# A graph network on one core: source blocks on half groups of 64 units, products split by halves, and one-hots shared out

### Which function is being tuned?

```python
edge_index = jnp.stack([src, dst])
x = _layernorm(x + _L0_gnn_ref(x, edge_index, edge_attr_32, ...))   # gated MLP messages, segment sum over dst
x = _layernorm(x + _L1_gnn_ref(x, edge_index, edge_weight))         # segment_sum(w * x[dst]) by src
x = _layernorm(x + _L2_gnn_ref(x, edge_index, ...))                 # two GCN convolutions, by degree
x = _layernorm(x + _L3_gnn_ref(x, edge_weight, ..., src, dst))      # segment_sum(w * x[src]) by dst, then a linear layer
# in each layer: messages = f(x[one end of the edge]); aggregated = segment_sum(messages, other end)
```

### What does the change do?

A source group now consists of two half groups of 64 units, and each half has its own source block; the list has 496 groups instead of 544, and the fill of the list in DRAM takes 166 transfers instead of 182. In the list's fold each one-hot product becomes two products over 64 rows, with two sums and two additions a group; the sums go round three pairs of banks. The one-hots of odd groups are made by GpSimd (a subtraction) and ScalarE (a square, then relu(1 - x)); VectorE makes the others. In an expansion each product becomes two over 64 columns of the one-hot, and GpSimd copies the two table blocks of a group into a buffer of four slots, from which TensorE reads them at a fixed address. The passes over destination groups keep their products. Tables of blocks grow to one entry a half group.

```diff
@@ -25,7 +25,7 @@
 UNIT = 4
 UNITS = P
 GROUP_ROWS = UNIT * UNITS
-SGROUPS = 544
+SGROUPS = 496
 FR = 16
 DR_SLOTS = 16
...
@@ -200,7 +199,9 @@
         SRT = blank[0:4 * UNIT, 128:256].bitcast(u8).rearrange("p (q e) -> p q e", q=4)
         OHB = [Zf[:, k * 512:(k + 1) * 512].bitcast(u8) for k in range(3)] + [Hf[:, 0:512].bitcast(u8)]
         HOT = [S[:, 0:UNIT, :], S[:, UNIT:2 * UNIT, :], CT[:, 0:UNIT, :], CT[:, UNIT:2 * UNIT, :]]
+        HOT_ODD = [HOT[1], HOT[3]] + [Zf[:, k * 512:(k + 1) * 512].rearrange("p (u e) -> p u e", u=UNIT) for k in (1, 2)]
         UR = MD[:, :, :].rearrange("p k t -> p (k t)")[:, 0:UR_SLOTS * UNIT * F].rearrange("p (k f) -> p k f", k=UR_SLOTS)
+        TB = Gf[:, 0:8 * F].rearrange("p (k h f) -> p k h f", k=4, h=2)
         NOROW = Zf[:, 0:UW]
         DRB = S[:, :, :].rearrange("p a b -> p (a b)")[:, 0:TCH * P // 2].bitcast(bf16).rearrange("p (c e) -> p c e", e=P)
 
...
@@ -442,7 +443,11 @@
 
         def added(n):
 
-            return SGROUPS * min(n, 1) + 2 * DGROUPS * max(n - 1, 0)
+            return 2 * folded(n)
+
+        FOLD_SLOT = (0, 1, 2, 0, 1, 2, 0, 1, 2, 0, 1, 2, 0, 1, 2, 1)
+        FOLD_BACK = [next(d for d in range(1, FR + 1) if FOLD_SLOT[(r - d) % FR] == FOLD_SLOT[r]) for r in range(FR)]
+        ADDED_FIRST = 8
 
         AGG_PARTS = {2: GROUPS, 3: GROUPS + CHUNKS, 4: 2 * GROUPS + CHUNKS}
         WEIGHTED = (False, True, False, False, True)
...
@@ -627,6 +632,19 @@
                 if DROUNDS % 2:
                     round_(DROUNDS - 1, 0)
 
+            def table_blocks(p, table):
+                pool.wait_ge(x_ready, p)
+                with pool.Fori(0, SROUNDS) as i:
+                    for r in range(FR):
+                        if r % 4 == 0:
+                            _, b = nc.values_load_multi_w_load_instructions(
+                                half_row[0:1, ds(i * (2 * FR) + 2 * r, 8)], engines=[mybir.EngineType.Pool], min_val=0, max_val=NREAL,
+                                skip_runtime_bounds_check_because="a half group's block is a count over NREAL blocks")
+                        pool.wait_ge(e_mm, i * FR + (listed(p) + r + 1))
+                        for h in range(2):
+                            last = pool.tensor_copy(TB[:, r % 4, h, :], table[:, ds(b[2 * (r % 4) + h], 1), :].rearrange("p b f -> p (b f)"))
+                        last.then_inc(tb_ready, 1)
+
             def stage_scaled(k, par, _):
 
                 pool.wait_ge(p_at, freed(1, k))
@@ -689,6 +707,13 @@
             pool.memset(NOROW[:, UNIT * F:UW].rearrange("p (u k) -> p u k", k=2)[:, :, 0:1], NOBODY).then_inc(steps_ready, 1)
             pool.wait_ge(steps_ready, 6)
             pool.dma_start(units_dram[NO_UNIT:NO_UNIT + P, :], NOROW).then_inc(s_norow, 16)
+            pool.wait_ge(du_mm, PAIRS + 1)
+            with pool.Fori(0, SROUNDS) as i:
+                for r in range(1, FR, 2):
+                    pool.wait_ge(s_rb[r // 2], i * 16 + 16)
+                    pool.wait_ge(fold_sum, i * FR + (r + FR - 7))
+                    pool.tensor_tensor(HOT_ODD[r // 2 % 4], iota_row[:, :].unsqueeze(1).to_broadcast([P, UNIT, P]),
+                                       RB[:, r, :, F:F + 1].to_broadcast([P, UNIT, P]), ALU.subtract).then_inc(pool_step, 1)
             pool.wait_ge(s_norow, 16)
             pool.wait_ge(s_meta, 16 * (SGROUPS // 4 + 1))
             skewed(pool, GROUPS, [(self_loops, 0)])
@@ -697,6 +722,7 @@
                     for g in range(GROUPS):
                         pool.wait_ge(centred, g + (CHUNKS + 2 * GROUPS + 1))
                         pool.memset(AGG[:, g * GB:(g + 1) * GB, :], 0.0).then_inc(agg_set, 1)
+                table_blocks(p, X if p == 4 else TX)
                 pool.wait_ge(agg_set, AGG_PARTS[p])
                 for k in range(UR_SLOTS):
                     pool.wait_ge(s_ur[k], 16 * (SGROUPS // UR_SLOTS * (p - 1) + 1))
...
@@ -940,48 +966,49 @@
                     unit_index(i)
                     messages(i, 1, b)
 
-            def fold_group(i, r, rows):
-                pe.wait_ge(fold_hot, i * FR + (r + 1))
-                pe.wait_ge(fold_added, i * FR + (r + 1))
-                for u in range(UNIT):
-                    last = mm(PS[r % 4][:, 0:F], HOT[r % 4][:, u, :], rows[u], start=(u == 0), stop=(u == UNIT - 1))
-                last.then_inc(fold_sum, 1)
-
-            def fold_halves(n, i, r):
-                pe.wait_ge(fold_hot, i * FR + (folded(n) + r + 1))
-                pe.wait_ge(fold_added, i * (2 * FR) + (added(n) + 2 * r - 2))
+            def half_products(banks_, hot, rows):
                 for u in range(UNIT):
                     for h in range(2):
                         own = slice(HUNITS * h, HUNITS * h + HUNITS)
-                        last = mm(PS[2 * (r % 4) + h][:, 0:F], HOT[r % 4][own, u, :], RD[own, r % DR_SLOTS, u * F:(u + 1) * F], start=(u == 0), stop=(u == UNIT - 1))
+                        last = mm(banks_[h][:, 0:F], hot[own, u, :], rows[own, u * rows.shape[1] // UNIT:u * rows.shape[1] // UNIT + F], start=(u == 0), stop=(u == UNIT - 1))
                 last.then_inc(fold_sum, 1)
+
+            def fold_rows(i, r):
+                if r % 2:
+                    pe.wait_ge(act_step, i * FR + (r + 2))
+                else:
+                    pe.wait_ge(fold_hot, i * (FR // 2) + (r // 2 + 1))
+                pe.wait_ge(fold_added, i * (2 * FR) + (ADDED_FIRST + 2 * (r - FOLD_BACK[r] + 1)))
+                half_products(PS[2 * FOLD_SLOT[r]:2 * FOLD_SLOT[r] + 2], HOT_ODD[r // 2 % 4] if r % 2 else HOT[r % 4], RB[:, r, :, :].rearrange("p u f -> p (u f)"))
+
+            def fold_halves(n, i, r):
+                pe.wait_ge(fold_hot, i * FR + (folded(n) - SGROUPS // 2 + r + 1))
+                pe.wait_ge(fold_added, i * (2 * FR) + (added(n) + ADDED_FIRST + 2 * (r - 3)))
+                half_products(PS[2 * (r % 4):2 * (r % 4) + 2], HOT[r % 4], RD[:, r % DR_SLOTS, 0:UNIT * F])
 
             with pe.Fori(0, SROUNDS) as i:
                 for r in range(FR):
-                    fold_group(i, r, [RB[:, r, u, 0:F] for u in range(UNIT)])
+                    fold_rows(i, r)
                     if r % 4 == 3:
                         q = r // 4
                         pe.wait_ge(src_ev, i * 4 + (q + 3))
                         nc.tensor.transpose(PS[6 + q % 2][0:4 * UNIT, 0:P], RB.rearrange("p r u f -> p (r u) f")[:, UNIT * (r - 3):UNIT * (r + 1), F], ident[:, :]).then_inc(src_t, 1)
 
-            def expand(p, table):
-
-                def group(b, i, r):
+            def expand(p):
+
+                def group(i, r):
+                    pe.wait_ge(tb_ready, i * FR + (listed(p) + r + 1))
                     pe.wait_ge(e_hot, i * FR + (listed(p) + r + 17))
                     pe.wait_ge(e_ev, i * FR + (listed(p) + r + 1))
                     for u in range(UNIT):
-                        last = mm(PS[2 + r % 4][:, u * F:(u + 1) * F], HOT[r % 4][:, u, :],
-                                  table[:, ds(b, 1), :].rearrange("p b f -> p (b f)"), start=True, stop=True)
+                        for h in range(2):
+                            own = slice(HUNITS * h, HUNITS * h + HUNITS)
+                            last = mm(PS[2 + r % 4][own, u * F:(u + 1) * F], HOT[r % 4][:, u, own], TB[:, r % 4, h, :], start=True, stop=True)
                     last.then_inc(e_mm, 1)
 
-                pe.wait_ge(x_ready, p)
                 with pe.Fori(0, SROUNDS) as i:
                     for r in range(FR):
-                        if r % 8 == 0:
-                            _, b = nc.values_load_multi_w_load_instructions(
-                                group_row[0:1, ds(i * FR + r, 8)], engines=[mybir.EngineType.PE], min_val=0, max_val=NREAL,
-                                skip_runtime_bounds_check_because="a group's block is a count over NREAL blocks")
-                        group(b[r % 8], i, r)
+                        group(i, r)
 
             def agg_pass(p):
                 with pe.Fori(0, DROUNDS) as i:
@@ -990,7 +1017,7 @@
                             pe.wait_ge(weighted, i * FR + r + 1)
                         fold_halves(p - 1, i, r)
 
-            expand(2, TX)
+            expand(2)
             agg_pass(2)
 
             def conv1(k, par, _):
...
@@ -1210,17 +1237,37 @@
                     msg_scale(i, h, True)
                 unit_copy(i)
 
-            with act.Fori(0, SROUNDS) as i:
+            def odd_hot(i, r):
+
+                hot = HOT_ODD[r // 2 % 4]
+                act.wait_ge(pool_step, i * (FR // 2) + (r // 2 + 5))
+                act_fn(hot, hot, ACT.Square).then_inc(act_step, 1)
+                act.wait_ge(act_step, i * FR + (r + 1))
+                act_fn(hot, hot, ACT.Relu, bias=1.0, scale=-1.0).then_inc(act_step, 1)
+
+            def list_columns(i, q):
+                act.wait_ge(src_t, i * 4 + (q + 5))
+                if q == 0:
+                    act.wait_ge(s_src, i * 64 + 16)
+                    act.wait_ge(s_meta, i * 64 + 16)
```

(118 more changed lines are left out.)

### Where does the old version spend its time?

The page is one execution under the profiler, slowest core; times in us unless marked ns, Lnnn a source line. Parts: engine busy times, 40 slices in busy tenths (PEclk is TensorE's granted clock), DMA queues, the critical chain, the costliest instruction groups (busy, mean ns, idle before and its releaser), DMA issues.

```text
span 9018.0 us, 244097 instructions
## 1 busy us (share of the span) xinstructions
PE 7388.9 (82%) x57193; PEld 6291.5 (70%) x57194; DVE 5972.5 (66%) x20456; ACT 3527.4 (39%) x11158; POOL 4854.5 (54%) x4975
## 2 busy tenths in 40 slices
PE   2788888888557777777779979988899888699888
PEld 2555555555446666666669979877699777698777
DVE  5777777777575555555549965688655787656887
ACT  5555555555242222222221155300155000456996
POOL 2777777777347777777770000277500677103773
PEclk5555555555566555565569989999899999899998
DMA  3455555554412222222227769755599557697555
GB/s 109 140 154 152 152 153 151 154 152 105 42 44 66 66 66 66 66 66 66 66 73 227 231 198 294 235 155 155 86 293 293 166 155 142 179 293 234 155 155 94
DMA packets 907577, 1318.84 MB, mean 146 GB/s; under 512 B 233795, under 2 KB 726557, under 8 KB 907391
## 3 DMA queue, kind: packets, MB, share of 16 engines
q1 hardware_dynamic: 592816, 754.91, 27.5%
q0 software_dynamic: 229664, 550.49, 24.7%
q10 hardware_dynamic: 85040, 12.78, 0.8%
HBM read 781.78 MB, written 535.77 MB: 146 GB/s over the span
## 4 chain that ended last, share of the span: by engine, by line
PE 32%; issue 24%; POOL 15%; DVE 12%; DMA 10%; DVEq 5%; ACT 1%; POOLq 1%; ACTq 0%; SPq 0%
PE banks L973 16%; POOL rows_dram L684 11%; PE banks L956 8%; DMA G<-table,idx_st 7%; PE banks L947 5%; POOL G L612 4%; DVE AGG L1760 3%; DMA BIG<-units_dram,idx_u 2%; DVE AGG L1419 2%; DVE S L1744 2%; DVEq L1403 1%; DVE Z L1442 1%; DVEq L1760 1%; DVEq L1763 1%; DMA rows_dram<-H,idx_st 1%
## 5 line engine op out<-in xcount | busy, mean ns | idle before, releaser
L621 POOL DMA_INDIRECT BIG<-units_dram,idx_u x1488 | 1489.4, 1001 | 1954.7 <-issue 1772.7
L684 POOL DMA_INDIRECT rows_dram<-H,idx_st x1664 | 1605.8, 965 | 515.9 <-issue 493.8
L612 POOL DMA_INDIRECT G<-table,idx_st x1664 | 1586.1, 953 | 548.9 <-issue 386.5
L763 PE MATMUL banks<-WE,CT 32*128 32x192 f32 x3328 | 788.3, 596 | 388.0 <-DVE Z L1442 363.1
L1232 ACT ACTIVATE MD<-banks 128x384 f32<-128x384 f32 x1632 | 800.4, 490 | 686.2 <-PE banks L973 686.2
L956 PE MATMUL banks<-BIG,S 64*128 64x96 f32 x11904 | 874.3, 289 | 207.7 <-DVE S L1744 184.2
L956 PEld LDWEIGHTS banks<-BIG,S 64*128 64x128 f32 x11904 | 758.3, 195 | 322.2 <-issue 276.0
L1760 DVE TENSOR_TENSOR AGG<-AGG,banks 128x96 f32 x2976 | 748.3, 251 | 330.7 <-PE banks L956 77.3
L956 PE MATMUL banks<-BIG,CT 64*128 64x96 f32 x11904 | 870.3, 288 | 83.8 <-DVE CT L1744 59.9
L763 PEld LDWEIGHTS banks<-WE,CT 32*128 32x128 f32 x3328 | 420.1, 306 | 703.8 <-DVE Z L1442 667.3
L956 PEld LDWEIGHTS banks<-BIG,CT 64*128 64x128 f32 x11904 | 754.8, 194 | 197.0 <-issue 186.2
(11 more groups left out here) (304 smaller groups left out, 13034.0 us busy)
## 6 DMA issues: line engine op xcount, KB each, us to landing
units_dram<-MD SPq DMA_DIRECT2D x1632, 192.0 KB, 4.0
rows_dram<-blank SPq DMA_DIRECT2D x182, 600.0 KB
BIG<-rows_dram SPq DMA_DIRECT2D x272, 400.0 KB, 3.7
Z<-src_dram SPq DMA_DIRECT2D x306, 256.0 KB, 4.3
BIG<-dst_dram SPq DMA_DIRECT2D x416, 128.0 KB, 3.1
CT<-in_eaT SPq DMA_DIRECT2D x1664, 16.0 KB
G<-table,idx_st POOLq DMA_INDIRECT x1664
rows_dram<-H,idx_st POOLq DMA_INDIRECT x1664, 2.3
```

The lines of the kernel that those rows point to most:

```text
L612: return pool.indirect_dma_start(out=G[:, u, 0:width], out_offset=None, in_=src_table, in_offset=bass.IndirectOffsetOnAxis(ap=idx_st[:, u: ...
L621: pool.indirect_dma_start(out=RD[:, r % DR_SLOTS, :], out_offset=None, in_=units_dram, in_offset=bass.IndirectOffsetOnAxis(ap=idx_u[:, par ...
L684: pool.indirect_dma_start(out=rows_dram, out_offset=bass.IndirectOffsetOnAxis(ap=idx_st[:, u:u + 1], axis=0), in_=MSG[:, u, :], in_offset= ...
L763: last = mm(z_banks[k][:, g, 0:192], EA[g][:, HALF * h + 2 * k + g, :], WE[EF * g:EF * g + EF, :], start=True, stop=True)
```

### How fast was the old version?

| | before |
|---|---|
| median of 3 runs | 9011.58 us |
| profiled execution, its own time | 9019.81 us |
| its span in the trace | 9018.0 us |
| PE busy | 7388.9 us (82%) |
| DVE busy | 5972.5 us (66%) |
| POOL busy | 4854.5 us (54%) |
| ACT busy | 3527.4 us (39%) |
| mean granted TensorE clock | 0.748 |

### What happened to the run time?

New time over old: 0.9978, so close to no change.

Over 20 runs the kernel after takes 8993.74 us (median, 8980.0 to 9012.02) against 9009.95 us for 20 runs of the kernel before: a recorded ratio of 0.9978, 95% interval 0.9971 to 0.9985 (the two medians alone give 0.9982). It is faster by 0.2%, where 4% slower was forecast. The two profiled executions have spans of 9018.0 and 8982.5 us.

What follows compares the result with a forecast made beforehand. TensorE was taken to bound the list's fold and the three expansions, before and after. The sum was 9012 + 89 (fold) + 255 (expansions) + 20 (handshakes) = 9376 us; predicted 9375 us, range 9150 to 9650.

Steps and rivals of the forecast that it cites:

- +89 in the list's fold: List's fold: 496 groups at 1.16 us give 575 us, plus about 15 us for the list's transposes: 590 against 501.
- +255 in the three expansions: Three expansions: each takes 575 us against 490, +85, if column halves overlap as row halves do.
- +20 for handshakes: Whole kernel: new handshakes between engines were put at 20 us in the sum.
- TensorE bounded the fold and the expansions before: Kernel before: TensorE busy 500.6 of 501 us in the fold, 489.1 of 490 us in an expansion.
- eight half products make a group cost 1.16 us of TensorE: Fold and expansions: 16 records a group at 0.0725 us each, read from the passes over destination groups.
- a column half costs what a row half costs: Expansions: column halves overlap as row halves do; if not at all, 0.112 us a record and about 10300 us, less likely.
- the strongest way to a faster kernel ended at the transfers: Expansions: column halves cost half a product or less, transfers allow 398 us, kernel 8825 us; faster by over 0.2%: 0.22.
- the other engines stay behind TensorE in the fold: Fold: VectorE needs 0.85 us a group, half a one-hot and two adds; GpSimd subtracts 1.1 us every second group.
- GpSimd's table copies were put at 0.41 us a group: Expansions: table copies at GpSimd's rate of 20.4 us per 9600 elements, 0.41 us a group, staying behind TensorE.

### Why was the prediction wrong?

The prediction summed to 9376 us: +89 in the list's fold, +255 in the three expansions, +20 for handshakes. Measured: +159, -200 and, over the whole, -0.22% (0.9971 to 0.9985). The kernel came out level because the three expansions shrank by 200 us, by column halves that run side by side and by 48 groups fewer, while the fold grew by 159 us, of which 101 went away again when only the order of VectorE's work was changed. The main cause of the miss is the price of a half product on TensorE, forecast at 1.16 us a group. It is 0.90 us in row halves (products over 64 rows of the one-hot, as in the fold) and 0.67 us in column halves (over 64 of its columns, as in an expansion). That is why an expansion took 422 us and not 575: 129 of the 153 us are the wrong price of row halves (446 us at 0.90), 24 are what column halves gain beyond it. The fold's own miss, 69 us the other way, took part of it back: 9376 - 459 + 69 = 8986 us, near the 8994 measured.

- **That TensorE bounded the fold and the expansions before** was right: busy 500.6 of 501 and 489.1 of 490 us.
- **That eight half products make a group cost 1.16 us of TensorE (the step that failed first, and the largest term).** The number came from the passes over destination groups, where 32 records of row halves began 2.32 us before the next 32 and nothing was taken to hold TensorE up. That was VectorE's cadence: one one-hot of 0.69 us and two chained additions every 1.17 us, while TensorE's weight loads stood idle for at least 0.19 us before each group. Where nothing holds TensorE up, a group of row halves takes 0.90 us, the same as four full products.
- **That a column half costs what a row half costs, so that an expansion takes 575 us (the step that turned the sign).** It costs less: 0.041 us a record, 0.67 us a group, against 0.90. With full products put back from the same copied table an expansion took 446 us or more and the kernel was 0.5% slower than before the change; with both halves on the same columns a record took 0.083 us and the expansion 665 us. So pairs of column halves run side by side, which is worth 24 of the 67 us that an expansion lost; 496 groups instead of 544 are the other 43. TensorE's own gain is larger, 0.23 us a group or 114 us an expansion; SyncE's queue let only the 24 through. The Trainium skill, page "TensorEngine Tiling (Array Packing)", section "Key Properties", states that different tiles can load weights and multiply in parallel; the trace agrees, 0.041 against 0.083 us.
- **That the strongest way to a faster kernel ended at the transfers, 398 us an expansion** named the right direction, and put too low a chance on it (0.22 on faster), but the floor was another. With half of the bytes of the stores gone an expansion still took 420 us. SyncE issues a store every 0.65 us, and with its loads 0.85 us a group. With the loads issued by ScalarE instead it fell to 399 us, with transfers busy 0.96. With halved stores as well it fell to 332.5 us, 0.67 us a group, where TensorE and SyncE's stores are both at their limit.
- **That the other engines stay behind TensorE in the fold, VectorE at 0.85 us a group.** This summed busy times. Two additions take 0.65 us or more and not 0.50; a load of block numbers of 0.60 us, once in four groups, was left out, and the sharing of one-hots uncovers it; and one-hots of VectorE took 0.82 us on average, one of them 1.35 us beside GpSimd's subtraction. The fold took 659 us against 590 forecast. With VectorE's one-hots two groups ahead instead of three, and no work changed, it took 558 us and the kernel was 1.3% faster than before the change. With all one-hots back on VectorE it took 665 us: as built, the sharing was worth 6 us. GpSimd's table copies were put at 0.41 us a group and took 0.61 (303 us in the first expansion), without holding TensorE up.
- **That 20 us go to new handshakes** had no source, and no stage shows such a term by itself.
- **That the clock stays up** was assumed without being said. In the fold the granted clock fell from 0.99 to 0.89, in short stretches at 1.2 GHz, one of them the 6.8 us from 4846.0. At 0.89, some 0.22 of 661 us, 145 us, ran at half clock with 1.76 us a group, 82 groups; the other 414 took 516 us, 1.25 each. Had the 82 run at 1.25 too, about 43 us would have been saved (an estimate). What brings the clock down is not shown. TensorE was busy throughout the fold before and 11.8 of 14 us ahead of one of the falls; but in the passes it was busy 573 of 662 us at a granted clock of 0.98 and in an expansion 355 of 422 us at 1.00, so idle time alone does not do it. With one-hots two groups ahead it was busy 534 of 560 us and the clock was 0.99.

Open: how the 101 us of the order of work divide among the covered load, the one-hots beside GpSimd and the clock; the run changed all three. And why the fold begins 10 us later.

### What carries over to other kernels?

A pace read from a stage is that of its slowest engine. Here 1.16 us a group was VectorE's pace and TensorE's price 0.90. Before using a pace as an engine's price, look at what the others do in the same stretch, and take the price where the engine has no wait. When half-size products are priced, column halves and row halves are different things, and each needs its own row. Work that is not counted as busy (issuing a transfer, 0.65 us from one to the next, or loading register values, 0.6 us) held up both stages here.

### What did the runs show of the hardware?

- Float32 products of 96 columns at a granted clock of 2.4 GHz: full 128 x 128 stationary 0.112 us a record; row halves in pairs 0.056; column halves in pairs 0.041; column halves on the same columns 0.083.
- A vector operation of 128 x 512 with two inputs in SBUF took 0.685 us alone and 1.35 us beside a GpSimd subtraction of 1.05 us; in this fold it took 0.69 us where no subtraction ran, 1.02 us on average beside one for over 0.3 us, and 0.82 us over all. The Trainium skill, "GPSIMD Engine Reference", section "Specifications", says that GpSimd shares its SBUF interfaces with VectorE, with contention for instructions with two SBUF inputs; the trace agrees, 1.02 against 0.69 us.
- SyncE needed 0.33 us for a DMA instruction and 0.65 us from one store to the next at its fastest, the same for 192 KB and for 96 KB.
- A load of eight register values on VectorE took 0.60 us; issued behind a one-hot it left a hole of 0.28 us, issued behind an addition one of 0.78 us.
